# Hand-over into a second attention: value products moved out of it, and the routing of the last batches reordered

**Profiler page.** The page is one execution under the profiler, slowest core; times in us unless marked ns, Lnnn a source line. Parts: engine busy times, 40 slices in busy tenths (PEclk is TensorE's granted clock), DMA queues, the critical chain, the costliest instruction groups (busy, mean ns, idle before and its releaser), DMA issues.

```text
span 368.5 us, 7849 instructions
## 1 busy us (share of the span) xinstructions
PE 321.3 (87%) x2614; PEld 238.3 (65%) x2614; DVE 193.1 (52%) x639; ACT 177.6 (48%) x610; POOL 135.5 (37%) x191
## 2 busy tenths in 40 slices
PE   7799899999999977999999958699999987499980
PEld 3476657757766547989974423477777766469880
DVE  4537335335314364667764537567777753427670
ACT  0734123022033253776664518768897882026550
POOL 5222451352353610000006035645575343635441
PEclk9999755555555578999987989989999999769996
DMA  7999910100092154677721003212232220059612
GB/s 179 327 293 287 288 33 7 32 21 10 30 307 74 43 134 134 189 237 221 218 87 41 4 7 92 82 50 83 90 102 87 74 72 10 15 134 297 203 36 71
DMA packets 43544, 43.34 MB, mean 118 GB/s; under 512 B 6497, under 2 KB 39505, under 8 KB 43489
## 3 DMA queue, kind: packets, MB, share of 16 engines
q1 hardware_dynamic: 35488, 32.21, 30.4%
q0 software_dynamic: 3040, 5.74, 5.4%
q10 hardware_dynamic: 4976, 4.90, 4.1%
HBM read 26.29 MB, written 17.07 MB: 118 GB/s over the span
## 4 chain that ended last, share of the span: by engine, by line
PE 60%; DVE 11%; issue 7%; DMA 6%; POOL 6%; ACT 4%; SPq 4%; POOLq 0%; ACTq 0%; DVEq 0%
PE bank_S L1891 7%; PE bank_S L1569 4%; PE bank_O L1613 4%; PE bank_O L1607 3%; PE bank_S L1583 3%; PE bank_S L1629 3%; PE bank_S L1593 3%; PE bank_S L1641 3%; DVE X L1266 3%; POOL G L738 2%; PE bank_M L1678 2%; PE bank_O L1900 2%; PE bank_S L1716 2%; PE bank_M L1900 2%; PE bank_T L1877 2%
## 5 line engine op out<-in xcount | busy, mean ns | idle before, releaser
L730 POOL DMA_INDIRECT dispatched<-XN,slot_u x40 | 40.8, 1020 | 23.8 <-DVE slot_u L1248 15.7
L867 ACT ACTIVATE scratch<-bank_S,negmax 128x77 f32<-128x77 f32 x128 | 39.6, 342 | 6.8 <-DVE negmax L1153 6.8
L738 POOL DMA_INDIRECT G<-expert_out,yslot x32 | 33.6, 1051 | 18.3 <-DMA expert_out<-OS 9.9
L819 ACT ACTIVATE QT<-bank_T 128x256 f32<-128x256 f32 (+2 forms) x47 | 16.4, 352 | 26.2 <-PE bank_T L1912 11.3
L867 ACT ACTIVATION_READ_ACCUMULATOR scratch<-bank_S,negmax 128x1 f32 x128 | 28.6, 223 | 0.0
L819 ACT ACTIVATE PT<-bank_T 77x512 f32<-77x512 f32 x40 | 21.8, 598 | 10.2 <-PE bank_T L1649 10.0
L1641 PE MATMUL bank_S<-W,XT 128*128 128x308 f32 x64 | 23.1, 491 | 3.7 <-ACT XT L819 3.7
L1181 DVE RECIPROCAL RS<-bank_O 128x128 f32<-128x128 f32 x8 | 7.7, 958 | 29.6 <-PE bank_O L1613 24.3
L763 POOL TENSOR_TENSOR late<-late,C 128x1 f32<-128x1 f32 x15 | 3.3, 223 | 51.5 <-DMA late<-wp_dram 51.5
L803 POOL DMA_INDIRECT result<-OS,token x15 | 14.4, 960 | 18.9 <-DVE OS L1482 18.2
L708 POOL TENSOR_SCALAR var_eps<-mv 128x1 f32<-128x1 f32 x8 | 2.1, 266 | 51.0 <-DVE mv L1097 51.0
(11 more groups left out here) (266 smaller groups left out, 845.4 us busy)
## 6 DMA issues: line engine op xcount, KB each, us to landing
dispatched<-zeros SPq DMA_DIRECT2D x8, 1024.0 KB, 9.4
W<-wp_dram SPq DMA_DIRECT2D x8, 578.0 KB, 3.6
late<-wp_dram SPq DMA_DIRECT2D x7, 578.0 KB, 3.8
QT<-dispatched SPq DMA_DIRECT2D x31, 128.0 KB, 2.7
expert_out<-OS ACTq DMA_DIRECT2D x31, 128.0 KB, 2.7
late<-wp_dram SPq DMA_DIRECT2D x15, 193.0 KB, 3.1
W<-wp_dram SPq DMA_DIRECT2D x2, 772.0 KB, 4.5
W<-wp_dram SPq DMA_DIRECT2D x2, 579.0 KB, 6.1
```

The costliest lines, as they stand in the source:

```text
L730: nc.gpsimd.indirect_dma_start(out=xs_dram, out_offset=bass.IndirectOffsetOnAxis(ap=slot_u[:, b, k:k + 1], axis=0), in_=XN[:, b, :], in_of ...
L738: nc.gpsimd.indirect_dma_start(out=G[:, b % 2, k, :], out_offset=None, in_=ys_dram, in_offset=bass.IndirectOffsetOnAxis(ap=yslot[:, b, k:k ...
L819: nc.scalar.activation(dst, src, func, **kw).then_inc(freed[bk], 1)
L867: ins = nc.scalar.activation(P[:, b % 2, g, M * j:M * j + M], bank[f"S{g}"][:, M * j:M * j + M], ACT.Exp, bias=negmax[:, g, j:j + 1], accu ...
```

**Starting point.**

- median of 3 executions: 370.19 us (368.09 to 371.6)
- profiled execution, its own time: 371.18 us
- its span: 368.5 us
- busy: TensorE (PE), VectorE (DVE), ScalarE (ACT), GpSimd (POOL): 87%, 52%, 48%, 37%
- chain that ended last: PE, DVE, issue, DMA, POOL, ACT: 60%, 11%, 7%, 6%, 6%, 4%
- first expert layer, from its first load to the last unit: about 130 to 191 us
- maps of the second attention to its first scores: about 192 to 219 us
- loop of the second attention, to the last routing: about 232 to 323 us

**Task.**

```python
# x: (8, 128, 128), ctx: (8, 77, 96), all float32; 16 heads in both attentions
x = x + attention_0(layernorm(x), ctx)                 # head width 8
x = x + experts_0(layernorm(x))                        # 16 experts, 4 per token
x = x + attention_1(layernorm(x), ctx)                 # head width 64

def attention_1(x, context, Wq, Wk, Wv, Wo, bo):
    q = (x @ Wq).reshape(B, Nq, h, dh)                 # h = 16, dh = 64
    k = (context @ Wk).reshape(B, Nk, h, dh)
    v = (context @ Wv).reshape(B, Nk, h, dh)
    attn = softmax(einsum('bqhd,bkhd->bhqk', q, k) / sqrt(dh))
    return einsum('bhqk,bkhd->bqhd', attn, v).reshape(B, Nq, h * dh) @ Wo + bo

def experts_1(x):                                      # x = x + experts_1(layernorm(x)); 8 experts, 1 per token
    logits = x @ Wr + br
    gate, idx = max(softmax(logits)), argmax(logits)
    ye = relu(x @ W1[e] + b1[e]) @ W2[e] + b2[e]       # of the expert e = idx of each token
    return ye * gate
```

**Patch.** The 16 value products were all made between the maps and the second batch: 4 between the two halves of the maps, 6 behind the maps, 4 behind the first scores, 2 behind the first transposes. Now the last four (12 to 15) are made ahead of the first expert layer, 0 to 5 behind the first scores, and 6 to 11 two by two in the loop's batches 1 to 3; all use the banks O and M. ScalarE copies out both parts of the last four maps, where VectorE had one of them. In the first batch VectorE scales the first half of the probabilities ahead of the second `combine`. The last batch gets a code of its own: routing of batch 4 ahead of its second probabilities, the last projection ahead of the rank of batch 5, and other banks for seven of the products. GpSimd starts its `meta` writes one batch earlier and makes that of batch 4 behind the last scatter.

```diff
@@ -122,8 +122,9 @@
 
 
 
-LAST = {("rank", 5, 0): "S0", ("xnT", 6, 0): "S1", ("logits", 6, 0): "S2", ("rank", 6, 0): "S3",
-        ("xnT", 7, 0): "T0", ("logits", 7, 0): "T1", ("rank", 7, 0): "S0"}
+LAST = {("rank", 4, 0): "S0", ("xnT", 5, 0): "S1", ("logits", 5, 0): "S0", ("pv", 7, 1): "S2", ("proj", 7, 0): "S3",
+        ("rank", 5, 0): "S0", ("xnT", 6, 0): "S1", ("logits", 6, 0): "M", ("xnT", 7, 0): "T0", ("rank", 6, 0): "S1",
+        ("logits", 7, 0): "T1", ("rank", 7, 0): "S0"}
 
 
 def bank_of(what, layer, b, n=0):
@@ -131,6 +132,11 @@
     if layer and (what, b, n) in LAST:
         return LAST[what, b, n]
     return BANK[layer]["pv"][n] if what == "pv" else BANK[layer][what]
+
+
+def values_in(b):
+
+    return (2 * b + 4, 2 * b + 5) if b < 4 else ()
 
 
 def plan_banks():
@@ -211,25 +217,23 @@
 
     def attention_1():
         maps(0)
-        values(0, 4)
         maps(1)
-        values(4, 6)
         use("T0", "xT", 0)
         scores(1, 0)
-        values(10, 4)
+        values(0, 3)
         transposed(1, 0, 0)
         transposed(1, 0, 1)
-        values(14, 2)
+        values(3, 1)
+        use("T0", "xT", 1)
         product("pv", 1, 0, 0)
-        use("T0", "xT", 1)
         transposed(1, 0, 2)
         transposed(1, 0, 3)
+        values(4, 2)
         product("pv", 1, 0, 1)
         scores(1, 1)
         use("T0", "xT", 2)
-        for b in range(1, B):
-            if b + 1 < B:
-                scores(1, b + 1)
+        for b in range(1, B - 1):
+            scores(1, b + 1)
             transposed(1, b, 0)
             transposed(1, b, 1)
             product("proj", 1, b - 1)
@@ -238,6 +242,8 @@
                 product("rank", 1, b - 3)
             transposed(1, b, 2)
             transposed(1, b, 3)
+            for n in values_in(b):
+                values(n, 1)
             if 0 <= b - 2:
                 product("xnT", 1, b - 2)
             if b + 2 < B:
@@ -245,9 +251,19 @@
             product("pv", 1, b, 1)
             if 0 <= b - 2:
                 product("logits", 1, b - 2)
+        transposed(1, B - 1, 0)
+        transposed(1, B - 1, 1)
+        product("proj", 1, B - 2)
+        product("rank", 1, B - 4)
+        product("xnT", 1, B - 3)
+        transposed(1, B - 1, 2)
+        transposed(1, B - 1, 3)
+        product("pv", 1, B - 1, 0)
+        product("logits", 1, B - 3)
+        product("pv", 1, B - 1, 1)
         product("xnT", 1, B - 2)
+        product("proj", 1, B - 1)
         product("rank", 1, B - 3)
-        product("proj", 1, B - 1)
         product("logits", 1, B - 2)
         product("xnT", 1, B - 1)
         product("rank", 1, B - 2)
@@ -285,6 +301,7 @@
 
     attention_0()
     tables(0)
+    values(12, 4)
     fixed_loop()
     attention_1()
     tables(1)
@@ -303,7 +320,7 @@
 
 def v1_bank(n):
 
-    return ("T0", "T1", "O", "M")[n % 4] if n < 10 else ("O", "M")[n % 2]
+    return ("O", "M")[n % 2]
 
 
 def map_bank(c, k):
@@ -785,18 +802,18 @@
                     route_rstd(1, b - 1)
                 if 0 <= b - 3:
                     scatter(1, b - 3)
-                if b == 6:
+                if b == 5:
                     pool.wait_ge(meta_zeroed, 16)
                     meta(0)
+                if b == 6:
                     meta(1)
-            meta(2)
-            scatter(1, B - 3)
+                    meta(2)
             meta(3)
             route_rstd(1, B - 1)
+            scatter(1, B - 3)
             scatter(1, B - 2)
-            meta(4)
             scatter(1, B - 1)
-            for b in range(5, B):
+            for b in range(4, B):
                 meta(b)
             for u in range(len(ORDER_1)):
                 pool.wait_ge(row_ready, u + 1)
@@ -884,9 +901,10 @@
 
             def map_out(half):
                 for c in range(8):
-                    bk = map_bank(c, 0)
-                    copy_out(bk, J(bk, "map", half, c, 0), A1[:, 4 * half:4 * half + 4, 2 * c, :],
-                             bank[bk][:, 0:308].rearrange("p (b m) -> p b m", b=4))
+                    for k in range(1 + (half == 1 and c >= 4)):
+                        bk = map_bank(c, k)
+                        copy_out(bk, J(bk, "map", half, c, k), A1[:, 4 * half:4 * half + 4, 2 * c + k, :],
+                                 bank[bk][:, 0:308].rearrange("p (b m) -> p b m", b=4))
 
             def v1_out(n):
                 bk, b, half = v1_bank(n), n // 2, n % 2
@@ -943,53 +961,55 @@
 
             def attention_1():
                 map_out(0)
-                v1_out(0)
-                v1_out(2)
                 map_out(1)
-                v1_out(4)
-                v1_out(6)
-                v1_out(8)
                 xT_out(0)
                 exps(0, 0)
                 exps(0, 1)
-                v1_out(11)
+                v1_out(1)
                 exps(0, 2)
-                v1_out(13)
                 exps(0, 3)
                 pT_out(1, 0, 0)
                 pT_out(1, 0, 1)
-                v1_out(14)
-                v1_out(15)
+                v1_out(3)
                 xT_out(1)
                 oT_out(1, 0, 0)
                 pT_out(1, 0, 2)
                 pT_out(1, 0, 3)
+                v1_out(5)
                 exps(1, 0)
                 exps(1, 1)
                 oT_out(1, 0, 1)
                 exps(1, 2)
                 xT_out(2)
                 exps(1, 3)
-                for b in range(1, B):
+                for b in range(1, B - 1):
                     if b > 1:
                         oT_out(1, b - 1, 1)
                     pT_out(1, b, 0)
                     pT_out(1, b, 1)
-                    if b + 1 < B:
-                        exps(b + 1, 0)
-                        exps(b + 1, 1)
+                    exps(b + 1, 0)
+                    exps(b + 1, 1)
                     oT_out(1, b, 0)
                     pT_out(1, b, 2)
                     pT_out(1, b, 3)
+                    for n in values_in(b)[1:]:
+                        v1_out(n)
                     if 0 <= b - 2:
                         xnT_out(1, b - 2)
                     if b + 2 < B:
                         xT_out(b + 2)
-                    if b + 1 < B:
-                        exps(b + 1, 2)
-                        exps(b + 1, 3)
+                    exps(b + 1, 2)
+                    exps(b + 1, 3)
                     if 0 <= b - 3:
                         gate_exp(b - 3, b - 2)
+                oT_out(1, B - 2, 1)
+                pT_out(1, B - 1, 0)
+                pT_out(1, B - 1, 1)
+                xnT_out(1, B - 3)
+                pT_out(1, B - 1, 2)
+                pT_out(1, B - 1, 3)
+                gate_exp(B - 4, B - 3)
+                oT_out(1, B - 1, 0)
                 oT_out(1, B - 1, 1)
                 xnT_out(1, B - 2)
                 xnT_out(1, B - 1)
@@ -1008,6 +1028,8 @@
             attention_0()
             gate_exps()
             nc.scalar.activation(act_in[:], ones[:, 0:1], ACT.Gelu_apprx_sigmoid)
+            for n in range(12, 16):
+                v1_out(n)
 
             def fixed_units():
                 for p in range(len(ORDER) + LAG_Y[0]):
@@ -1164,7 +1186,7 @@
                 nc.vector.tensor_tensor(pg, pg, r[:, :, None].to_broadcast([128, 2 * GH, M]), ALU.mult).then_inc(p_ready, 1)
 
             def map_out(half):
-                for c in range(8):
+                for c in range(8 - 4 * half):
                     bk = map_bank(c, 1)
                     dve.wait_ge(filled[bk], J(bk, "map", half, c, 1))
                     nc.vector.tensor_copy(A1[:, 4 * half:4 * half + 4, 2 * c + 1, :],
@@ -1310,40 +1332,46 @@
             def attention_1():
                 maxima_1(0, 0)
                 maxima_1(0, 1)
-                v1_out(10)
+                v1_out(0)
+                scaled(0, 0)
+                v1_out(2)
                 combine(1)
-                scaled(0, 0)
-                v1_out(12)
+                scaled(0, 1)
                 attn_norm(1)
-                scaled(0, 1)
                 combine(2)
+                v1_out(4)
                 maxima_1(1, 0)
                 attn_norm(2)
                 maxima_1(1, 1)
                 scaled(1, 0)
-                for b in range(1, B):
+                for b in range(1, B - 1):
                     scaled(b, 1)
-                    if b + 1 < B:
-                        maxima_1(b + 1, 0)
+                    maxima_1(b + 1, 0)
                     if 0 <= b - 3:
                         choose(1, b - 3)
                     if b + 2 < B:
                         combine(b + 2)
                     proj_out(1, b - 1)
-                    if b + 1 < B:
-                        maxima_1(b + 1, 1)
+                    maxima_1(b + 1, 1)
                     if 0 <= b - 3:
                         place(1, b - 3)
+                    for n in values_in(b)[:1]:
+                        v1_out(n)
                     if b + 2 < B:
                         attn_norm(b + 2)
-                    if b + 1 < B:
```

(66 more changed lines are left out.)

**Effect.** The edit saved 2.1% of the run time.

| | before | after |
|---|---|---|
| median of 10 executions | 368.67 us (366.15 to 371.6) | 361.16 us (359.01 to 367.74) |
| ratio, with its 95% interval | | 0.979 (0.974 to 0.984) |
| profiled execution, its own time | 371.18 us | 362.27 us |
| its span | 368.5 us | 359.7 us |
| busy: PE, DVE, ACT, POOL | 87%, 52%, 48%, 37% | 87%, 53%, 50%, 38% |

The account below looks back on a forecast made before the run. The second attention's first scores were held by VectorE's value copies, not data, on the path setting the end. Hand-over -11.5, expert layer +2, first batch +2.5, loop +4.5, last batch -2: -4.5 us, so 365.5 us, between 359.5 and 371.0.

Parts of the forecast that it names:

- the main mechanism: Second attention: first scores wait for VectorE's value copies, not data; removing these starts them about 11.5 us sooner.
- the first expert layer: Four values ahead of it take an estimated 4 us, about 2 hidden behind the first token load; expert loop 2 us later.
- the first batch: Second attention: combine(1) stands behind the scaling and two value copies, so statistics, next gather and combine(2) come 2.5 us later.
- the hand-over: From the maps to the second attention's first scores: start at about 207.5 us instead of 219.02, gaining about 11.5 us.
- the loop: Batches 1 to 3 each get two value products; VectorE waits ahead of attn_norm: 1.5 us a batch, 4.5 us in all.
- the last batch: Second probabilities no longer wait behind a rank; projection about 2.4 us earlier, added meta write costs about 0.5: gain 2 us.
- the case in which free time in the loop hides the values: Loop batches 1 to 3: if the slots hide the value products, the kernel takes 361 us; no separate chance given.
- what holds them is VectorE's copying: Second attention's first scores: combine(0) waits until 214.80 us for VectorE's value copies; without them about 203 us.
- VectorE's earlier wait for the exponentials: Loop, ahead of attn_norm: VectorE already waited 1.48 us there; weighed in counting 1.5 us a batch for the values.

**Why the prediction was right, and which of its terms were off.**

The forecast was 365.5 us with a range of 359.5 to 371.0 us, and faster; the kernel took 361.16 us, 0.979 of before. The direction and the main mechanism held; the sum was 4.3 us too careful. Of these, 1.5 us are the starting point: the forecast counted from the 370.19 us of three executions, and ten gave 368.67 us. In the two profiled executions the terms add up to -6.75 us where -4.5 us were forecast: the first expert layer came out 3.3 us better, the first batch 0.9 us and the hand-over 0.6 us, the loop 1.5 us worse and the last batch 1.1 us. So errors cancelled, and it is luck that the result is the 361 us that the prediction named for the case in which free time in the loop hides the values: they were not hidden.

**The main cause.** The first scores of the second attention come 12.1 us sooner behind the first map (15.58 us instead of 27.69 us), because no value product and no value copy stands between the maps and the first batch any more. The forecast was 11.5 us. Not all of the 12.1 us is the change's: some 1.7 us, as the kernel with VectorE's combine moved lets estimate, are a higher clock of TensorE in the first maps, 1.00 instead of 0.53. The gain as such is no accident of one execution: from the first map to the combine of the fourth batch it was 41.2 to 42.3 us in three kernels with the whole change in this stretch, and 51.3 to 52.5 us in three with the old order at this place, whose first maps all ran at the lower clock. Of the 12.1 us, moving VectorE's first combine ahead of its value copies, alone, brought 5.9 us, of which 1.7 us were that clock. Letting ScalarE copy the last four of VectorE's maps is worth 2.8 us: with these copies given back to VectorE the scores came 18.41 us behind the first map. Between these two kernels, 21.84 us and 18.41 us, lie 3.4 us that came when the value products left TensorE's queue and their copies the other two; no kernel moved TensorE's products alone. The products take 9 us, of which not all count, since with VectorE's combine moved ahead they ran in part beside its chain. So the step "what holds them is VectorE's copying" was only part of the truth: VectorE's combine waited for copies, but TensorE, too, was busy with the products until 214.15 us, and with VectorE's combine moved ahead TensorE came to the normalized tokens 1.6 us after they were ready, behind its last value products. Both had to go. The Trainium skill (PSUM — Partial Sum Buffer, section "Engine vs sequencer instructions") says that the queues of ScalarE, VectorE and GpSimd are strictly first in, first out, and that matmuls start and complete in program order. The traces agree: the gather of batch 0 was issued by 198.35 us, and its combine stood until 214.80 us behind copies that did not concern it.

**The price in the loop.** The forecast was 1.5 us for each of three batches, 4.5 us; measured were 6.0 us (47.88 us instead of 41.89 us from combine(3) to combine(7)). With the six value products left out, the stretch was 41.95 us and the kernel some 5 us faster than the kernel after, so the products are the price and not the earlier start. The steps of the three batches grew by 2.35, 1.46 and 1.77 us, and the one behind them by 0.41 us. The second and third of these are firm, within 0.1 us in all kernels; the first is not, since that step varied between 9.5 and 12.2 us in kernels without such products. They lie between combine and attn_norm: 5.23, 4.00 and 3.95 us there became 7.51, 5.46 and 5.61 us, since VectorE first waits some 0.8 to 1.0 us for a value and then copies it for 0.69 us, and the next batch's tokens, scores and exponentials hang on attn_norm. VectorE's earlier wait for the exponentials, which the forecast weighed against this, lies behind attn_norm and grew with the rest (1.48 us before, 2.26 us after). The mechanism was named rightly, and its size for the second and third batch nearly so (1.5 us each); what the forecast lacks lies mainly in the first, where it is least sure.

**The values ahead of the first expert layer.** The forecast was a loss of 2 us: four products of which two hide behind the first load. In sum they cost nothing. The layer did start later, 6.39 us behind its first token load instead of 2.41 us, but its fifth unit cannot start before its tokens come, 9.9 us behind that load in the trace of before and in that of after. In the rows of the load queue four weight loads (3.7 us) stand ahead of these tokens; no run moved them. The room has an end: with these values alone in the kernel before, at half clock, the load queue waited 1.5 us for the first unit, and the fifth came 10.9 us behind the first load. From the fifth unit on the layer even ran faster: its fifth to eighth units took 4.62 us instead of 6.28 us. Before, TensorE waited 3.72 us for the tokens, and the first four products behind that wait took 1.91 us, at a granted clock of 0.53, nearly all at the lower of its two levels (1.2 GHz); now the wait is 0.25 us and they take 1.03 us, at the full 2.4 GHz. Filler on constant data in the values' place gave the same 4.62 us, so it is the clock. The Trainium skill (TensorE: Matmul & The Clock Gate, section "What's actually happening") says that the clock is halved by default and that activity releases it; the trace agrees, with a granted clock of 0.79 in the 8 us around and behind the wait of 3.72 us and 1.00 where that wait is filled. To the first map 1.3 us were gained; that stretch was 59.4 to 60.7 us in five traces with the values in this place, 59.7 us with the filler, and 61.0 and 61.7 us in two with neither. In the kernel before, moving these four values alone made no measurable difference (0.997, 0.991 to 1.003), so the gain is below one per cent of the time, and a loss of 2 us lies outside the interval. This term, +2 us forecast and -1.3 us measured, is the largest miss of the sum.

**The first batch.** The forecast was 2.5 us later; from the first scores to combine(3) it was 1.6 us. This is luck in part: the eight products of the first scores took 2.34 us instead of 3.90 us, at full clock, and if all of these 1.6 us count, it would have been 3.1 us without them. That clock is not a sure gain of the change: in three other kernels with this first batch the same products took 4.0 to 4.5 us, and the stretch was 2.3 to 4.7 us longer than before. The new order of this batch was not tried by itself.

**The last batch.** The forecast was a gain of 2 us at the end. The last slot came 3.0 us sooner, and 1.8 us of that were lost by the first use of the row words: 0.4 us by the added write (the last one ended 6.46 us behind the last slot, 6.06 us before), as forecast at 0.5 us, and 1.4 us by the load of the row words, 5.0 us instead of 3.6 us from its issue. The latter is not the new order's doing for certain: with the loop's values left out, the same order had a load of 3.9 us. With the old order put back, the stretch to the last slot was 22.14 us again, and in three kernels with the new one it was 18.8 to 19.2 us; the times of the kernel with the old order put back scatter too much to price the tail in whole runs, and by the traces it stays open between 0.8 and 3.1 us.

**What to carry to other kernels.**

Work that depends on nothing late has two costs: its time on the engine that makes it, and its place in the in-order queue of the engine that copies it out. Before moving it, find for each place which load or chain ends the wait there: in front of a wait for a load it was free and kept TensorE's clock up, while in a loop whose chain runs through the copying engine each pair of products of 1.9 us cost 1.5 to 1.8 us in the two batches where it can be told for certain. A copy behind the instruction that the next batch hangs on may cost less (not tried here); read the price from the step of the loop, not from the idle share of the engine.

**What the runs showed of the hardware.**

TensorE's granted clock differs between executions at the same place: over the first 3 us of maps it was 0.50 to 0.58 in four traces and 1.00 in four others, and in two kernels with the same work ahead of them the first eight map products took 2.32 us and 1.31 us. What this costs depends on what follows: the next maps started 2.81 us behind the first in both of these, and the one with the slow start needed 1.7 us more for the first half of its maps; with the old last batch put into the kernel after, the first eight took 2.42 us and the first scores still came 15.73 us behind the first map, against 15.58 us with a fast start. Differences of 2 us between single traces of such a kernel are therefore no evidence by themselves; here it needed a second kernel with the same work ahead to set them apart.
